# Graph attention kernel: order of the maximum, the fold and the gathers in the first edge loop

**Profiler page.** How to read it: one execution, slowest core, us unless ns; L and a number is a source line. 1 busy time by engine, 2 the same in 40 slices (tenths; PEclk the granted TensorE clock), 3 DMA queues, 4 the chain that set the end, 5 groups by cost and what they waited for, 6 DMA issues and landing times.

```text
span 1139.9 us, 14204 instructions
## 1 busy us (share of the span) xinstructions
PE 941.3 (83%) x3938; PEld 621.1 (54%) x3938; DVE 977.6 (86%) x1440; ACT 529.6 (46%) x1689; POOL 627.7 (55%) x542
## 2 busy tenths in 40 slices
PE   5999288888888888898899999468777777778995
PEld 3655265555555555565488755234444444444885
DVE  6675699999999999999797765499999999998965
ACT  2000277777777777777581310044444444443013
POOL 1176578877878788778200002257777777772000
PEclk9999699999999999999899999879999999999998
DMA  8312647766767676766300514358888888884201
GB/s 286 112 58 61 220 144 219 202 205 191 214 185 209 187 210 199 202 182 202 138 2 1 194 56 154 131 169 280 279 278 280 280 281 278 282 280 128 80 29 40
DMA packets 46958, 203.16 MB, mean 178 GB/s; under 512 B 9222, under 2 KB 10360, under 8 KB 46664
## 3 DMA queue, kind: packets, MB, share of 16 engines
q0 software_dynamic: 35776, 170.96, 48.4%
q1 hardware_dynamic: 11144, 31.73, 7.7%
HBM read 190.43 MB, written 12.23 MB: 178 GB/s over the span
## 4 chain that ended last, share of the span: by engine, by line
PE 32%; DVE 27%; issue 19%; POOL 17%; DMA 2%; ACT 2%; DVEq 1%; SPq 0%; ACTq 0%; POOLq 0%
PE ps L1325 14%; POOL gring L555 14%; DVE z L1055 13%; PE ps L1455 11%; DVE z L1102 7%; PE ps L1423 4%; POOL fring L560 3%; DVE lgt L1073 2%; PE ps L1458 1%; DMA gring<-fs_table,srcq 1%; DVE z L1107 1%; DVE gmax L1078 1%; DMA fring<-fd_table,dstrow 1%; PE ps L1406 1%; PE ps L1312 1%
## 5 line engine op out<-in xcount | busy, mean ns | idle before, releaser
L555 POOL DMA_INDIRECT gring<-fs_table,srcq x344 | 415.7, 1208 | 272.1 <-DMA fs_table<-vres 134.2
L1423 PE MATMUL ps<-gring,lnwb 128*128 128x388 f32 x688 | 240.2, 503 | 84.9 <-ACT lnwb L649 84.9
L1423 PE MATMUL ps<-gring,ident 128*128 128x388 f32 x688 | 254.9, 511 | 62.6 <-ACT gring L641 38.7
L641 ACT ACTIVATE gring<-gring 128x96 f32<-128x96 f32 x1024 | 276.8, 361 | 1.4
L1423 PEld LDWEIGHTS ps<-gring,lnwb 128*128 128x128 f32 x688 | 129.4, 193 | 193.7 <-ACT lnwb L649 90.3
L1423 PEld LDWEIGHTS ps<-gring,ident 128*128 128x128 f32 x688 | 124.2, 193 | 167.8 <-ACT gring L641 60.5
L1055 DVE TENSOR_TENSOR z<-gring,fring 128x1552 f32<-128x1552 f32 x86 | 152.8, 1777 | 14.7 <-DMA fring<-fd_table,dstrow 10.7
L1107 DVE SCALAR_TENSOR_TENSOR z<-z,a 128x770 f32<-128x770 f32 x172 | 158.5, 959 | 1.5
L1055 DVE TENSOR_TENSOR z<-gring,ps 128x1540 f32<-128x1540 f32 x86 | 150.9, 1755 | 9.6 <-ACT ps L657 9.5
L1102 DVE SCALAR_TENSOR_TENSOR z<-z,ps 128x1536 f32<-128x1536 f32 x86 | 150.9, 1754 | 2.9
L1455 PE MATMUL ps<-vres,gring 128*128 x564 | 144.6, 397 | 3.0 <-POOLq L610 1.0
(11 more groups left out here) (262 smaller groups left out, 804.7 us busy)
## 6 DMA issues: line engine op xcount, KB each, us to landing
gring<-fs_table,srcq POOLq DMA_INDIRECT x344, 4.6
fs_table<-vres SPq DMA_DIRECT2D x10, 388.0 KB, 2.4
fd_table<-vres SPq DMA_DIRECT2D x8, 388.0 KB, 2.4
gring<-in_L_gnn_W1s_dram SPq DMA_DIRECT2D x1, 2304.0 KB, 11.1
vres<-in_L_gnn_W1d_dram SPq DMA_DIRECT2D x1, 2304.0 KB, 18.2
gring<-in_L_gnn_Wos_dram SPq DMA_DIRECT2D x1, 2304.0 KB, 8.4
vres<-in_L_gnn_Wod_dram SPq DMA_DIRECT2D x1, 2304.0 KB, 10.5
h_saved<-vres SPq DMA_DIRECT2D x1, 1920.0 KB, 8.9
```

Of the source, the lines that this page charges most:

```text
L555: po.indirect_dma_start(gring[:, u, j, :], None, fs_table[l], bass.IndirectOffsetOnAxis(ap=srcq[:, t, j:j + 1], axis=0))\
L641: last = nc.scalar.activation(part, part, ACT.Copy, scale=gring[:, u, j, at + HD:at + HD + 1])
L1423: last = mm(ps[:, bank + hf, 0:HALF], by, gring[:, u, j, hf * HALF:(hf + 1) * HALF], start=(at == 0), stop=(at == G - 1), skip_group_check ...
```

**Starting point.**

| | before |
|---|---|
| time, median of 3 | 1141.22 us (1139.04 to 1141.45) |
| profiled execution: time, span | 1141.73 us, 1139.9 us |
| granted TensorE clock, mean over the span | 0.966 |
| busy over the span: TensorE, VectorE, ScalarE, GpSimd | 83%, 86%, 46%, 55% |
| busy in 160 to 310 us (first loop), of 150 us: TensorE, VectorE, ScalarE, GpSimd | 128.35, 142.61, 114.16, 122.27 us |
| busy in 640 to 1060 us (second loop, for the most part), of 420 us: the same | 334.54, 370.43, 148.23, 238.68 us |
| chain that ended last: TensorE, VectorE, issue, GpSimd | 32%, 27%, 19%, 17% |
| a gather of source rows: mean on GpSimd, median from issue to landing | 1.208 us, 4.6 us |

**Reference program.**

```python
def gatv2(x, src, dst, Ws, bs, Wd, bd, attn):
    H, D = attn.shape
    fs = (x @ Ws + bs).reshape(-1, H, D)
    fd = (x @ Wd + bd).reshape(-1, H, D)
    e = jax.nn.leaky_relu(fs[src] + fd[dst], 0.2)
    logits = jnp.einsum('ehd,hd->eh', e, attn)
    m = jax.ops.segment_max(logits, dst, num_segments=N)
    ex = jnp.exp(logits - m[dst])
    denom = jax.ops.segment_sum(ex, dst, num_segments=N)
    alpha = ex / denom[dst]
    out = jax.ops.segment_sum(alpha[:, :, None] * fs[src], dst, num_segments=N)
    return jax.nn.elu(out)
```

**Modification.** In the first loop the maximum and the subtraction of a tile move from the tile's end to behind the next tile's first addition (`shifted`). TensorE folds the next tile ahead of all four sums of a tile, where one sum came ahead of the fold. ScalarE copies the tile before out between its second and third weighed edge, where it did so after the third. Each source gather waits for the sum of its own edge, in the order of the sums, where they waited in pairs; the destination gather counts on a semaphore of its own and waits for the last reader of its slot. VectorE's loop of the first stage has six tiles in a trip, where it had three.

```diff
-        PER = (5, 4)
+        PER = (4, 4)
...
-                    po.wait_ge(dlt_ready[l], t - (RING - 1))
+                    po.wait_ge((loop_step[0], fd_up[1])[l], (PER[0] * (t - RING) + 2, t - (RING - 1))[l])
                     destinations(l, t, u)
                     if l == 0:
                         weigh3(t - RING)
-                    po.wait_ge(sum_mm[l], (t - RING) * G + 2)
-                    sources(l, t, u, 0)
-                    po.wait_ge(sum_mm[l], (t - RING) * G + 4)
-                    sources(l, t, u, 1)
+                    for at, j in enumerate(ORDER[l]):
+                        po.wait_ge(sum_mm[l], (t - RING) * G + at + 1)
+                        source(l, t, u, j)
...
+                        if not tail and j == 2:
+                            if early is not None:
+                                save(0, t - 1, early)
...
                         for u in range(SIX):
-                            weigh(0, i * SIX + u, u % RING)
-                            save(0, i * SIX + (u - 1), (u - 1) % 2)
+                            weigh(0, i * SIX + u, u % RING, False, (u - 1) % 2)
...
-                ve.wait_ge(rows_in_a[l][u], (trip + 1) * 48)
+                ve.wait_ge(rows_in_a[l][u], (trip + 1) * 32)
+                if l:
+                    ve.wait_ge(fd_up[l], t + 1)
+                else:
+                    ve.wait_ge(rows_in_d[l][u], (trip + 1) * 16)
...
                     a01 = pair(0, ROW)
+                    if not first:
+                        shifted(t - 1, (u - 1) % RING)
                     need(a01)
                     relu_weigh(0).then_inc(z_ready, 1)
...
-                    ve.wait_ge(fold_read, t + 1)
-                    need(r23)
-                    m = mark(nc.vector.tensor_reduce(maxima(l, t), lgt[:, :, :].rearrange("p g h -> p h g"),
-                                                     axis=AX.X, op=ALU.max))
-                    need(m)
-                    tt(dlt[:, u, :, :], lgt[:, :, :], bc(maxima(l, t), 1, G), ALU.subtract).then_inc(dlt_ready[l], 1)
...
+            def shifted(t, u):
+
+                ve.wait_ge(loop_step[0], (t + 1) * PER[0])
+                ve.wait_ge(fold_read, t + 1)
+                nc.vector.tensor_reduce(maxima(0, t), lgt[:, :, :].rearrange("p g h -> p h g"),
+                                        axis=AX.X, op=ALU.max).then_inc(max_step, 1)
+                ve.wait_ge(max_step, t + 1)
+                tt(dlt[:, u, :, :], lgt[:, :, :], bc(maxima(0, t), 1, G), ALU.subtract).then_inc(dlt_ready[0], 1)
...
-                for t in range(RING):
-                    logits(l, t, t, 0, t == 0)
-                with ve.Fori(1, LOOPS) as i:
-                    for u in range(RING):
-                        logits(l, i * RING + u, u, i)
+                trip = (SIX, RING)[l]
+                for t in range(trip):
+                    logits(l, t, t % RING, t // RING, t == 0)
+                with ve.Fori(1, (QT - 1) // trip) as i:
+                    for u in range(trip):
+                        logits(l, i * trip + u, u % RING, i * (trip // RING) + u // RING)
...
+                if l == 0:
+                    shifted(QT - 1, (QT - 1) % RING)
...
-                add_edge(l, t, u, 0, first, 2 * slot)
                 if l == 0:
                     fold(t + 1)
-                for at in range(1, G):
-                    add_edge(l, t, u, at, False, 2 * slot)
+                for at in range(G):
+                    add_edge(l, t, u, at, first, 2 * slot)
```

More of the change, by code:

```diff
@@ L106, in gnn_kernel @@
         head_of = sb("head_of", [P, P])
-        A_BANK = 4
+        A_BANK, FOLD_BANK, FD_AT = 4, 6, 3072
         diags = lnwb[:, :].rearrange("p (r g n) -> p r g n", r=RING, g=G)
@@ L300, in gnn_kernel @@
         rows_in_a = [[sem(f"rows_in_a{l}_{r}") for r in range(RING)] for l in range(2)]
+        rows_in_d = [[sem(f"rows_in_d{l}_{r}") for r in range(RING)] for l in range(2)]
         rows_in_b = [[sem(f"rows_in_b{l}_{r}") for r in range(RING)] for l in range(2)]
@@ L311, in gnn_kernel @@
         fold_read = sem("fold_read")
+        max_step = sem("max_step")
         a_up = sem("a_up")
-        fd_up = sem("fd_up")
+        fd_up = [sem(f"fd_up{l}") for l in range(2)]
         max_known = sem("max_known")
@@ L552, in _, with source @@
                                       bass.IndirectOffsetOnAxis(ap=e0i[:, t:t + 1], axis=0)).then_inc(srcq_in, 16)
[L553 to L557, removed]
+            def source(l, t, u, j):
+                po.indirect_dma_start(gring[:, u, j, :], None, fs_table[l],
+                                      bass.IndirectOffsetOnAxis(ap=srcq[:, t, j:j + 1], axis=0))\
+                    .then_inc((rows_in_a, rows_in_b)[j // 2][l][u], 16)
             def destinations(l, t, u):
@@ L561, in destinations @@
                                       bass.IndirectOffsetOnAxis(ap=dstrow[:, t:t + 1], axis=0))\
-                    .then_inc(rows_in_a[l][u], 16)
+                    .then_inc(rows_in_d[l][u], 16)
             def first_gathers(l):
@@ L569, in first_gathers @@
                 for t in range(2):
-                    sources(l, t, t, 0)
-                    sources(l, t, t, 1)
+                    for j in range(G):
+                        source(l, t, t, j)
                 for k in range(4):
@@ L575, in first_gathers @@
                     destinations(l, t, t)
-                sources(l, 2, 2, 0)
-                sources(l, 2, 2, 1)
+                for j in range(G):
+                    source(l, 2, 2, j)
             def weigh3(t, j=G - 1):
@@ L626, in copy_hT, with weigh @@
                                      ACT.Copy).then_inc(hT_ready, 1)
-            def weigh(l, t, u, tail=False):
+            def weigh(l, t, u, tail=False, early=None):
                 act.wait_ge(dlt_ready[l], t + 1)
@@ L650, in weigh, with lift @@
                                              scale=dlt[:, u, j, 0:1]).then_inc(prod_ready[l], 1)
-            def lift(t, u, trip):
-                act.wait_ge(rows_in_a[1][u], (trip + 1) * 48)
+            def lift(l, t, u, trip):
+                wide = (ROW, D + 2)[l]
+                act.wait_ge(rows_in_d[l][u], (trip + 1) * 16)
                 if not isinstance(t, int) or t:
-                    act.wait_ge(loop_step[1], t * PER[1] - 2)
-                nc.scalar.activation(psf[:, 3072:3072 + D + 2], fring[:, u, 0:D + 2], ACT.Copy).then_inc(fd_up, 1)
+                    act.wait_ge(loop_step[l], t * PER[l] - 2)
+                nc.scalar.activation(psf[:, FD_AT:FD_AT + wide], fring[:, u, 0:wide], ACT.Copy).then_inc(fd_up[l], 1)
             def save(l, t, slot):
@@ L696, in _ @@
                     for t in range(SIX):
-                        weigh(0, t, t % RING)
-                        if t:
-                            save(0, t - 1, (t - 1) % 2)
+                        weigh(0, t, t % RING, False, (t - 1) % 2 if t else None)
                     with act.Fori(1, LOOPS // 2) as i:
                         for u in range(SIX):
-                            weigh(0, i * SIX + u, u % RING)
-                            save(0, i * SIX + (u - 1), (u - 1) % 2)
+                            weigh(0, i * SIX + u, u % RING, False, (u - 1) % 2)
                     weigh(0, QT - 1, 0, True)
                 else:
-                    lift(0, 0, 0)
+                    lift(1, 0, 0, 0)
                     for t in range(RING):
-                        lift(t + 1, (t + 1) % RING, (t + 1) // RING)
+                        lift(1, t + 1, (t + 1) % RING, (t + 1) // RING)
                         if t > 1:
@@ L713, in _ @@
                         for u in range(RING):
-                            lift(i * RING + (u + 1), (u + 1) % RING, i + 1 if u == RING - 1 else i)
+                            lift(1, i * RING + (u + 1), (u + 1) % RING, i + 1 if u == RING - 1 else i)
                             save(1, i * RING + (u - 2), (u - 2) % RING)
@@ L1053, in pair @@
                     two = slice(2 * half, 2 * half + 2)
-                    fd = psf[:, 3072:3072 + wide] if l else fring[:, u, 0:wide]
+                    fd = psf[:, FD_AT:FD_AT + wide] if l else fring[:, u, 0:wide]
                     return mark(tt(z[:, two, 0:wide], gring[:, u, two, 0:wide], bc(fd, 1, 2), ALU.add))
-                ve.wait_ge(rows_in_a[l][u], (trip + 1) * 48)
+                ve.wait_ge(rows_in_a[l][u], (trip + 1) * 32)
[3 more added lines that the diff above has]
+                    ve.wait_ge(rows_in_d[l][u], (trip + 1) * 16)
                 if l == 0:
@@ L1071, in logits @@
                                                        axis=AX.X, op=ALU.add))
+                    assert r23 == per
                     ve.wait_ge(folded, t + 1)
                     nc.vector.tensor_reduce(lgt[:, 0:2, :],
-                                            ps[:, 6, 0:2 * H * FW].rearrange("p (j h n) -> p j h n", j=2, h=H),
```

(10 more changed lines are left out.)

**Outcome.** The kernel needs nearly the same time, 0.41% more.

| | before | after |
|---|---|---|
| median | 1140.1 us (1137.53 to 1141.45, 10 runs) | 1145.01 us (1141.99 to 1145.43, 10 runs) |
| ratio to before | | 1.0041, 95% interval 1.003 to 1.0052 |
| span of the profiled run | 1139.9 us | 1143.1 us |
| VectorE, GpSimd busy in 340 to 540 us, of 200 | 190.67, 160.11 us | 197.97, 172.26 us |
| granted TensorE clock, mean over the span | 0.966 | 0.969 |

What follows compares the result with a forecast made beforehand. VectorE was taken to bound the first loop, at 9.96 us a tile. The terms gave 1141.2 - 18.5 - 3.5 + 1 = 1120 us; the forecast was put at 1121 us, range 1114 to 1131.

Steps and rivals of the forecast that it cites:

- The step that failed: First loop: GpSimd's gathers stretch while VectorE adds, but fall in step with it; no size of its own was given.
- 0.44 us less a tile: First loop, VectorE from reduction to relu: 2.82 us becomes about 2.37 by the new order, 18.5 us over 42 tiles.
- The four parts given in the forecast: VectorE's reduction to relu in the new order: 0.33 + 1.67 and 0.25 + 0.10 us, put at about 2.37 us.
- 3.5 us from seven loop edges fewer: VectorE's first loop: an edge costs about 0.5 us, so seven trips fewer give 3.5 us.
- The sums being later, 1 us at the end: TensorE's last sum of a tile comes about 1 us later, a cost paid once, behind the last tile.
- Nothing of the second loop: Second loop: no gain or loss expected from the change.
- Gathers too late for VectorE: First loop: later sums delay gathers 3 us more, VectorE waits 1 us a tile, 1163 us; chance of slower 0.07.

**Why the prediction was wrong.**

The forecast was 1121 us (1114 to 1131) for 1141 us; measured were 1145.01 us against 1140.1 (ratio 1.0041).

**The main cause.** In the changed kernel GpSimd's product of edge 3 (1.48 us) ran into VectorE's first addition of the next tile, and the addition took 2.60 us in place of 1.77. That is 0.83 us in each of 39 tiles, 32.4 us, and more than the change saved. The proof is one exchange: with the product put ahead of the destination gather in the changed kernel, and all work kept, the product ended 0.30 us before the addition, the addition took 1.76 us, the tile 9.32 us in place of 10.15, and the kernel 1112.42 us (ratio to before 0.9753, 0.9727 to 0.9778). In that run the destination gather ran over the start of the addition in its stead and did not stretch it. The same swap in the kernel before put the product on the second addition, which then took 3.50 or 2.25 us in 14 tiles, and the kernel became slower, at 1155.72 us.

**How it comes about and why it stays.** In the changed kernel GpSimd was never idle for another engine between 150 and 540 us. A gather begun during the second addition ends 0.8 us after it; then come a gather, the destination gather and the product, and the product ends about 6.6 us after the start of that addition. The next first addition is due 5.6 us after it in the new order, so it is caught for 1.0 us. Its late end holds up the gather behind the product in turn (2.34 us for 0.95). Both engines lose time together, so the product stands in the same place in the next tile: it began 0.51 to 0.53 us before the addition in all 39. In the old order the addition was due 6.3 us after it, with three small operations ahead of it, and the same product caught only the subtraction. The timeline of the kernel before, fourth tile:

```profile
165.55 1.48 POOL L583 TENSOR_TENSOR gring<-gring 128x768 f32<-128x768 f32 x1
...
166.41 0.20 DVE L1078 TENSOR_REDUCE gmax<-lgt 128x32 f32 x1 [0.25 <-DVE lgt L1073]
166.89 0.20 DVE L1081 TENSOR_TENSOR dlt<-lgt,gmax 128x32 f32<-128x32 f32 x1 [0.28 <-DVE gmax L1078]
```

It cost 0.28 us there, and as much in the third and the fifth tile, where the subtraction itself took 0.66 and 0.46 us in place of 0.19. From the sixth tile on four more subtractions met the product, in the 6th, 15th, 27th and 39th tile, and each at an edge of the loop:

```profile
276.17 0.46 DVE L1081 TENSOR_TENSOR dlt<-lgt,gmax 128x32 f32<-128x32 f32 x1
```

There they cost next to nothing, since the idle time of the edge, 0.42 us elsewhere, fell to 0.14 to 0.19. In the other tiles from there on the product had ended before the subtraction began. That the edges gave GpSimd the room for it is likely, but no run took them away in the old order. The change itself took away the small operations that had stood between the product and the addition.

**Which operations exclude each other.** The addition has two inputs in SBUF, and the product reads SBUF. By the trace the addition ended 1.64 us after the product in all 39 tiles, where it takes 1.77 us alone. The Trainium skill, on its page "SBUF — State Buffer", section "SBUF: two separate sides", states that a VectorE operation with two inputs in SBUF and a GpSimd operation that reads SBUF exclude each other for a whole instruction. For the addition and the product the trace agrees. In section "Who interferes with whom" of the same page, the Trainium skill infers that such an operation of VectorE does not hold up the descriptors of GpSimd's own DMAs. Here the gathers begun during an addition took 2.1 to 2.3 us for 0.95 from the fourth tile on, and the measurement decides.

**The step that failed.** The forecast said that GpSimd's gathers stretch while VectorE adds, but fall in step with it. That is right of the gathers: in the changed kernel each one begun during an addition ended 0.81 to 0.86 us after it. It left out the other direction: it never asked what GpSimd's product does to an addition, nor where the product would stand in the new order. The trace of before had it, in the 0.28 us above and in the longest of the 86 additions, 2256 ns where the median is 1769, in the second tile, where it too ended 1.64 us after a product. The query for the additions' line in the kernel before (min/median/max in ns):

```profile
L1055 DVE TENSOR_TENSOR z<-gring,fring x86: 1760/1769/2256, 126.3 to 548.2; 128x1552 f32<-128x1552 f32 x86
```

The rows that the forecast chose came from tiles without it.

**The other terms.**
- 0.44 us less a tile from the new order of maximum and subtraction: right. The tiles that the product missed took 9.32 us, against 9.76. The four parts given in the forecast add up to 2.35 us and not to its 2.37; with the product ahead, reduction to relu took 2.38 us (404.29 to 406.67).
- 3.5 us from seven loop edges fewer: too small, and not for their number. An edge cost 0.5 us in the kernel before; with the product ahead, all 40 tiles from the third to the 42nd took 9.31 to 9.32 us, those at an edge too, so all 12 edges came free, 12 x 0.5 = 6 us. With three tiles a trip again VectorE was not idle before any addition but the first either, and the kernel took 1143.79 us, so the length of the trip had no part in the loss. With the fold behind the first sum again an edge still cost some 0.2 us. VectorE's sequencer had waited for the maximum right before the edge, and no longer does; that this frees the edge was not tried by itself.
- The sums being later, 1 us at the end: about right. From the start of the last tile's first addition to the second loop's first addition it was 190.8 us before and 191.6 after. The granted clock was at its lower level (1.2 GHz) at other places of this stretch, 560.1 to 566.9 us before and 573.5 to 580.3 after, so the 0.8 us are not shown to be the sums'.
- Nothing of the second loop: it gained 2.6 us. From the start of its first addition to that of its last it was 304.9 us before and 302.3 after, and 302.3 in each variant of the changed kernel. Before, its third and fourth tile took 8.1 and 8.2 us where the others took 7.1, since VectorE waited twice for ScalarE's copy of the destination row:

```profile
757.87 1.76 DVE L1055 TENSOR_TENSOR z<-gring,ps 128x1540 f32<-128x1540 f32 x1 [0.88 <-ACT ps L657]
766.05 1.76 DVE L1055 TENSOR_TENSOR z<-gring,ps 128x1540 f32<-128x1540 f32 x1 [0.98 <-ACT ps L657]
```

  After, both waits are gone. The gathers' semaphores were changed in this loop too; which part did it was not tried.
- Gathers too late for VectorE, the feared way to a slower kernel: it did not happen. In 150 to 540 us VectorE waited for no row, neither in the changed kernel nor with the product ahead. The sign came out as in that rival, by another mechanism.
- Had the product missed the additions, the gain would have been larger than forecast: 1112.42 us, below the range of 1114 to 1131, for the edges, the second loop and a shorter start.

**The account.** From the first addition of the third tile to that of the last: before 544.77 - 146.93 = 397.8 us (40 x 9.77, 12 edges of 0.5, about 1 in single tiles); after 549.78 - 144.51 = 405.3 us (40 x 9.32 and 39 x 0.83). That is 7.4 us more. The start was 2.4 us shorter, the way to the second loop 0.8 us longer and the second loop 2.6 us shorter; together 3.2 us more, the difference of the two spans.

**What remains open.** The fold ahead of the sums helped to put GpSimd one gather late: with the fold behind the first sum again, the product cleared the addition in 19 tiles of about 9.5 us, then met it in the rest, and the kernel took 1136.1 us. It is not settled what moved it in the middle of the loop, nor why GpSimd's product is let in ahead of an addition that began before it (below). The waits of single gathers and the earlier copy were not tried alone.

**What to carry to other kernels.**

When two engines hold each other up only in certain pairs of operations, a reordering must be laid out in time for both: mark where each such operation of the one stands in the other's tile, and what stood between them. Small operations next to a long one can be a cushion, and shortening a tile moves everything that is tied to its other end. Look for the pair in the trace beforehand: the same shape on the same engine with two durations, and the end of the longer one at a fixed distance from the end of an operation on another engine.

**What the runs showed of the hardware.**

- An addition of VectorE with both inputs in SBUF (128 x 1552) that overlaps GpSimd's product in SBUF ends 1.64 us after the product, against 1.77 us for its whole duration alone: 2.60 us where 0.96 us were covered, 3.50 us where the product began 0.38 us into it (kernel before, product moved ahead). In this last case the addition gave way though its record began first. In the second tile of the changed kernel it was the other way round (second addition): the addition (138.88 us) kept its 1.77 us and the product, begun 0.15 us later, took 2.94. The Trainium skill (page "SBUF — State Buffer", section "SBUF: two separate sides") says that whichever starts first holds the ports; by the records' starts the 3.50 us do not fit that, and it wasn't tried further.
- A gather of GpSimd begun during such an addition ended 0.81 to 0.90 us after it, in the kernel before and the changed one alike, and took up to 2.5 us for 0.95. A gather already running when the addition began kept its 0.95 us, and the addition its 1.77 (changed kernel: gather from 411.39 us, addition from 412.16).
- Of the two additions of a tile with the same shape only the one that meets the product is stretched. VectorE's operations with an operand in PSUM kept their 1.75 us beside a product (before: 431.15 us, product from about 432), and the reduction with its one input in SBUF kept 1.77 us with the whole product inside (before: 412.89 us, product from 413.15 to 414.63).
- Such a lock can be steady: 39 tiles in a row within 0.02 us of 10.15, and in one kernel both paces, 9.44 and 10.15 us, one after the other.
